# A time mixer's wide VectorE operations in pieces of 256 columns, its scans piece by piece in turn

### What does this kernel compute?

```python
# tok: per image, 1024 queries x 8 heads, each samples a 2x2 patch of 64 channels
q_feat  = bilinear_sample(feature_map, ref[:, :, None, :])[:, :, 0]      # fixed grid
sampled = bilinear_sample(feature_map, ref + off * scale)                # gathered
keys, values = sampled @ W_k.T, sampled @ W_v.T
out = softmax(q . k / sqrt(dh)) . v
# attn: the mixer's recurrence over the 1024 tokens, per channel
def step(carry, kv):
    p, q, o = carry
    no = jnp.maximum(o, u + kt)
    A, E = jnp.exp(o - no), jnp.exp(u + kt - no)
    y = (A * p + E * vt) / (A * q + E)
    no2 = jnp.maximum(w + o, kt)
    A2, E2 = jnp.exp(w + o - no2), jnp.exp(kt - no2)
    return ((A2 * p + E2 * vt, A2 * q + E2, no2), y)
x = x + sr * y @ Wo
x = x + sigmoid(h2 @ Wr_ffn) * (relu(h2 @ Wk_ffn) ** 2 @ Wv_ffn)
# ffn: logits -> argmax expert -> relu(relu(x W1 + b1) W2 + b2)
```

### Which lines change?

Each operation of 1024 columns in the mixer becomes four of 256, and the grid product eight of 4 x 64 columns. A scan's piece starts from the last state of the piece before. The two running sums take turns, a piece of state_q and then a piece of state_p; a piece of the running max takes turns with the difference of the piece before. Arithmetic, slots and the signals to other engines stay: the last piece signals.

```diff
+PIECES = 4
+PIECE = NQ // PIECES
...
+        def piece(c, shift=0):
+            return slice(c * PIECE + shift, (c + 1) * PIECE + shift)
... in grid_corners
-                dve.tensor_tensor(px, px, wt, ALU.mult).then_inc(grid_weighed.sem, 1)
+                for t in range(TILES):
+                    of = slice(4 * t, 4 * t + 4)
+                    last = dve.tensor_tensor(px[:, of, :], px[:, of, :], wt[:, of, :], ALU.mult)
+                last.then_inc(grid_weighed.sem, 1)
... in running_max
-                step(dve.tensor_tensor_scan(state_o[:, 1:NQ + 1], decay[:, 0:1].broadcast_to([P, NQ]), xc[:, :],
-                                            state_o[:, 0:1], ALU.add, ALU.max))
-                dve.scalar_tensor_tensor(hn[:, :], xc[:, :], decay[:, 1:2], state_o[:, 0:NQ],
-                                         ALU.add, ALU.subtract).then_inc(diff_ready.sem, 1)
+                for c in range(PIECES):
+                    n = mark(dve.tensor_tensor_scan(state_o[:, piece(c, 1)], decay[:, 0:1].broadcast_to([P, PIECE]),
+                                                    xc[:, piece(c)], state_o[:, c * PIECE:c * PIECE + 1],
+                                                    ALU.add, ALU.max))
+                    if c > 0:
+                        mark(diff(c - 1))
+                    after(n)
+                diff(PIECES - 1).then_inc(diff_ready.sem, 1)
... in running_sums
-                n = mark(dve.tensor_tensor(xc[:, :], wide[:, 3, :], rs1[:, :], ALU.mult))
-                mark(dve.tensor_tensor_scan(state_q[:, 1:NQ + 1], wide[:, 2, :], wide[:, 3, :],
-                                            state_q[:, 0:1], ALU.mult, ALU.add))
-                after(n)
-                step(dve.tensor_tensor_scan(state_p[:, 1:NQ + 1], wide[:, 2, :], xc[:, :],
-                                            state_p[:, 0:1], ALU.mult, ALU.add))
+                scaled = [mark(dve.tensor_tensor(xc[:, piece(c)], wide[:, 3, piece(c)], rs1[:, piece(c)], ALU.mult))
+                          for c in range(PIECES)]
+                for c in range(PIECES):
+                    first = slice(c * PIECE, c * PIECE + 1)
+                    n = mark(dve.tensor_tensor_scan(state_q[:, piece(c, 1)], wide[:, 2, piece(c)], wide[:, 3, piece(c)],
+                                                    state_q[:, first], ALU.mult, ALU.add))
+                    after(m if c else scaled[c])
+                    m = mark(dve.tensor_tensor_scan(state_p[:, piece(c, 1)], wide[:, 2, piece(c)], xc[:, piece(c)],
+                                                    state_p[:, first], ALU.mult, ALU.add))
+                    after(n)
+                after(m)
... in mixed_sums, and so for its other five products, mixed_exponent, mixed and gate_exponent
-                a = mark(dve.tensor_tensor(hn[:, :], wide[:, 0, :], state_q[:, 0:NQ], ALU.mult))
+                for c in range(PIECES):
+                    a = mark(dve.tensor_tensor(hn[:, piece(c)], wide[:, 0, piece(c)], state_q[:, piece(c)], ALU.mult))
```

More of the change, by code:

```diff
@@ L1103, in running_max, with diff @@
                 dve.wait_ge(gate_r_ready.sem, gate_r_ready.at(it, 2))
-                step(dve.tensor_tensor_scan(state_o[:, 1:NQ + 1], decay[:, 0:1].broadcast_to([P, NQ]), xc[:, :],
-                                            state_o[:, 0:1], ALU.add, ALU.max))
-                dve.scalar_tensor_tensor(hn[:, :], xc[:, :], decay[:, 1:2], state_o[:, 0:NQ],
-                                         ALU.add, ALU.subtract).then_inc(diff_ready.sem, 1)
+                def diff(c):
+                    return dve.scalar_tensor_tensor(hn[:, piece(c)], xc[:, piece(c)], decay[:, 1:2], state_o[:, piece(c)],
+                                                    ALU.add, ALU.subtract)
+                for c in range(PIECES):
[6 more added lines that the diff above has]
+                diff(PIECES - 1).then_inc(diff_ready.sem, 1)
             def running_sums(it):
@@ L1120, in mixed_sums @@
+                after(m)
             def mixed_sums(it):
                 dve.wait_ge(output_gates.sem, output_gates.at(it, 1))
-                a = mark(dve.tensor_tensor(hn[:, :], wide[:, 0, :], state_q[:, 0:NQ], ALU.mult))
-                b = mark(dve.tensor_tensor(rs1[:, :], wide[:, 1, :], rs1[:, :], ALU.mult))
-                c = mark(dve.tensor_tensor(wide[:, 0, :], wide[:, 0, :], state_p[:, 0:NQ], ALU.mult))
-                after(a)
-                d = mark(dve.tensor_tensor(hn[:, :], hn[:, :], wide[:, 1, :], ALU.add))
@@ L1128, in mixed_sums @@
-                after(c)
-                mark(dve.tensor_tensor(wide[:, 0, :], wide[:, 0, :], rs1[:, :], ALU.add))
+                for c in range(PIECES):
+                    a = mark(dve.tensor_tensor(hn[:, piece(c)], wide[:, 0, piece(c)], state_q[:, piece(c)], ALU.mult))
+                for c in range(PIECES):
+                    mark(dve.tensor_tensor(rs1[:, piece(c)], wide[:, 1, piece(c)], rs1[:, piece(c)], ALU.mult))
+                for c in range(PIECES):
+                    b = mark(dve.tensor_tensor(wide[:, 0, piece(c)], wide[:, 0, piece(c)], state_p[:, piece(c)], ALU.mult))
@@ L1130, in mixed_sums @@
+                after(a)
+                for c in range(PIECES):
+                    d = mark(dve.tensor_tensor(hn[:, piece(c)], hn[:, piece(c)], wide[:, 1, piece(c)], ALU.add))
+                after(b)
+                for c in range(PIECES):
+                    mark(dve.tensor_tensor(wide[:, 0, piece(c)], wide[:, 0, piece(c)], rs1[:, piece(c)], ALU.add))
                 after(d)
-                dve.scalar_tensor_tensor(hn[:, :], rs2[:, :], 1.0, hn[:, :],
-                                         ALU.add, ALU.mult).then_inc(quotient_log_arg.sem, 1)
+                for c in range(PIECES):
+                    last = dve.scalar_tensor_tensor(hn[:, piece(c)], rs2[:, piece(c)], 1.0, hn[:, piece(c)],
+                                                    ALU.add, ALU.mult)
@@ L1135, in mixed_exponent @@
+                last.then_inc(quotient_log_arg.sem, 1)
             def mixed_exponent(it):
                 dve.wait_ge(quotient_log.sem, quotient_log.at(it, 1))
-                dve.tensor_tensor(hn[:, :], hn[:, :], relu_r[:, :], ALU.add).then_inc(quotient_exp_arg.sem, 1)
+                for c in range(PIECES):
+                    last = dve.tensor_tensor(hn[:, piece(c)], hn[:, piece(c)], relu_r[:, piece(c)], ALU.add)
+                last.then_inc(quotient_exp_arg.sem, 1)
             def mixed(it):
@@ L1141, in mixed @@
                 dve.wait_ge(quotient.sem, quotient.at(it, 1))
-                dve.tensor_tensor(wide[:, 0, :], wide[:, 0, :], hn[:, :], ALU.mult).then_inc(mixed_ready.sem, 1)
+                for c in range(PIECES):
+                    last = dve.tensor_tensor(wide[:, 0, piece(c)], wide[:, 0, piece(c)], hn[:, piece(c)], ALU.mult)
+                last.then_inc(mixed_ready.sem, 1)
                 if isinstance(it, int) and it == 0:
@@ L1160, in gate_exponent @@
                 dve.wait_ge(gate_log.sem, gate_log.at(it, 2))
-                dve.tensor_tensor(rs2[:, :], rs2[:, :], relu_r[:, :], ALU.add).then_inc(gate_exp_arg.sem, 1)
+                for c in range(PIECES):
+                    last = dve.tensor_tensor(rs2[:, piece(c)], rs2[:, piece(c)], relu_r[:, piece(c)], ALU.add)
+                last.then_inc(gate_exp_arg.sem, 1)
             def add_ffn(it, h):
```

### What did one profiled run look like?

One profiled execution on the slowest core, in us unless ns is written; L12 is line 12 of the kernel. 1 busy time (PEld: TensorE's weight loads), 2 busy tenths in 40 slices (PEclk: granted clock), 3 DMA queues, 4 the chain that ended last, 5 costly groups with the idle time before them and its releaser, 6 DMA issues.

```text
span 3729.2 us, 33872 instructions
## 1 busy us (share of the span) xinstructions
PE 2549.7 (68%) x10680; PEld 1648.7 (44%) x10680; DVE 2323.3 (62%) x3092; ACT 1343.0 (36%) x2326; POOL 2145.8 (58%) x2052
## 2 busy tenths in 40 slices
PE   2556767676586757758676675757667675776788
PEld 2434445444454445434444443434445443444443
DVE  3655767575576757657675666757657675666661
ACT  1323333343333324323342333324333342433364
POOL 5564666566476656656566475646657566566600
PEclk6778888888798888879887897878878888888899
DMA  4232323323233232322323232222322323232300
GB/s 142 75 96 72 96 84 89 88 87 100 74 88 92 87 91 86 98 80 79 93 84 98 72 103 77 85 86 86 94 85 82 92 85 98 81 86 82 84 10 11
DMA packets 139226, 314.68 MB, mean 84 GB/s; under 512 B 68912, under 2 KB 69296, under 8 KB 134960
## 3 DMA queue, kind: packets, MB, share of 16 engines
q0 software_dynamic: 98304, 268.57, 25.0%
q1 hardware_dynamic: 40880, 45.58, 3.7%
HBM read 305.62 MB, written 8.40 MB: 84 GB/s over the span
## 4 chain that ended last, share of the span: by engine, by line
DVE 35%; another core or an unknown queue 31%; PE 16%; issue 12%; ACT 5%; DVEq 0%; DMA 0%; ACTq 0%; SPq 0%
DVE weighed L1044 8%; PE work_ps L472 5%; DVE scores L1079 4%; PE points_ps L513 3%; DVE products L1072 3%; DVE scores L1059 3%; DVE products L1056 2%; PE work_ps L494 2%; PE work_ps L573 2%; PE kv_ps L525 1%; PE work_ps L603 1%; DVE state_p L1117 1%; DVE state_q L1114 1%; DVE state_o L1104 1%
## 5 line engine op out<-in xcount | busy, mean ns | idle before, releaser
L457 POOL DMA_INDIRECT gathered<-pixels,index x2048 | 2145.6, 1048 | 1401.4 <-DVE weighed L1044 732.0
L707 ACT ACTIVATE sampled_t<-points_ps 128x512 f32<-128x512 f32 x256 | 153.3, 599 | 1456.8 <-remote 858.2
L525 PE MATMUL kv_ps<-kv_sb,sampled_t 128*128 128x256 f32 x2048 | 513.0, 405 | 206.9 <-issue 166.9
L513 PE MATMUL points_ps<-c_sb,weighed 128*128 128x128 f32 x4096 | 540.4, 289 | 139.7 <-DVE weighed L1044 126.4
L513 PEld LDWEIGHTS points_ps<-c_sb,weighed 128*128 128x128 f32 x4096 | 503.9, 151 | 253.6 <-DVE weighed L1044 162.1
L1044 DVE TENSOR_TENSOR weighed<-gathered,mix 128x1024 f32<-128x1024 f32 x512 | 600.2, 1213 | 8.2 <-remote 6.5
L525 PEld LDWEIGHTS kv_ps<-kv_sb,sampled_t 128*128 128x128 f32 x2048 | 407.0, 203 | 305.9 <-issue 199.2
L1056 DVE TENSOR_TENSOR products<-kv_ps,queries 128x1024 f32<-128x1024 f32 x128 | 156.1, 1219 | 448.2 <-remote 417.8
L472 PE MATMUL work_ps<-hn,w_sb 128*128 128x512 f32 x544 | 316.1, 705 | 159.5 <-ACT wide L772 106.6
L1072 DVE TENSOR_TENSOR products<-kv_ps,probs 128x1024 f32<-128x1024 f32 x128 | 156.2, 1220 | 368.1 <-ACT probs L712 350.3
L603 PE MATMUL work_ps<-nm,w_sb 128*128 128x512 f32 x544 | 283.0, 602 | 8.3 <-DVE xm L1207 6.0
(11 more groups left out here) (167 smaller groups left out, 3308.9 us busy)
## 6 DMA issues: line engine op xcount, KB each, us to landing
grid_px<-grid SPq DMA_DIRECT2D x32, 1024.0 KB
gathered<-pixels,index POOLq DMA_INDIRECT x2048
out<-rm SPq DMA_DIRECT2D x32, 256.0 KB
w_sb<-weights SPq DMA_DIRECT2D x1, 1984.0 KB, 8.9
moe_hidden<-consts SPq DMA_DIRECT2D x1, 512.0 KB, 9.8
attended<-cls SPq DMA_DIRECT2D x1, 512.0 KB, 11.5
c_sb<-consts SPq DMA_DIRECT2D x1, 192.0 KB, 5.1
w_sb<-weights SPq DMA_DIRECT2D x1, 192.0 KB, 5.1
```

The lines of the kernel that those rows point to most:

```text
L457: pool.indirect_dma_start(gathered[:, n % RING, k * PATCH:(k + 1) * PATCH], None, pixels, bass.IndirectOffsetOnAxis(ap=index[:, n // TILES ...
L513: mm = pe.matmul(points_ps[:, j * P:(j + 1) * P], weighed[:, n % 2, at:at + 2 * C], ident, is_transpose=True, start=(q == 0), stop=(q == 3))
L525: mm = pe.matmul(kv_ps[:, 2 * (n % 2) + j // 2, (j % 2) * 2 * P:(j % 2 + 1) * 2 * P], sampled_t[:, n % 2, j, :], kv_sb[:, :], start=True, ...
```

### What were the times without the change?

| | |
|---|---|
| timed, median of 3 | 2934.29 us |
| profiled execution, its span | 3729.2 us |
| PE, DVE, ACT, POOL busy in it | 2549.7, 2323.3, 1343.0, 2145.8 us |
| gathers on POOL (L457) | 2048, from 0.940 to 3.009 us, median 0.946 us |
| chain that ended last | DVE 35%, unknown queue 31%, PE 16%, issue 12%, ACT 5% |
| TensorE clock granted, mean | 0.841 |

### Did it help?

The edit saved 3.8% of the run time.

The changed kernel takes 2821.66 us (2819.33 to 2822.29, four runs) against 2932.99 us of the kernel before (2930.71 to 2934.55, four runs): a ratio of 0.962, 95% interval 0.9606 to 0.9634, 111 us faster. Its profiled execution spans 2820.3 us, close to the timed runs; in that of before, TensorE stood still for 10 to 20 us at a time, so that its idle times are not those of the timed runs.

A forecast was written before the change was run, and what follows sets the result against it. The prediction took the gathers' descriptor work on POOL as the bound. From the timed 2934 us, 100 to 140 us saved, some 20 us of DVE's starts coming back and the later stages giving back a little more: 2830 us, 2750 to 2930.

The forecast's parts named there:

- POOL's own pace is the time: Gathers on POOL: in the timed run POOL hardly waits for DVE; 2997 us without that wait, close to the timed 2934 us.
- the stretching, a gather's time over its undisturbed 0.946 us, lies at the operations that are cut: POOL's gathers beside the cut DVE operations: 2.86 us beside the state_o scan, 1.97 us among six wide products, undisturbed 0.95 us.
- About 200 us of stretching: All 2048 gathers on POOL: a mean of 1048 ns against 0.95 us undisturbed makes about 200 us of stretching.
- a third to a half remains: Gathers beside the cut operations: each waits for one or two short pieces, so a third to a half of the stretching remains.
- The saving of 100 to 140 us: POOL's gathers: 100 to 140 us saved through less stretching beside the cut operations.
- The price on DVE, 75 us, of which some 20 come back: DVE: 56 more starts at 0.08 us per iteration, some 75 us; most fits into idle time, some 20 us lengthen the run.
- The rival, DVE as the bound: DVE bounds the timed run: 75 us of new starts land on the path, 40 us of gathers saved, 2970 us; slower 0.13.

### Why was the prediction right, and where its steps missed?

The forecast was 2830 us, 2750 to 2930, faster; 2821.66 us came. The main cause is shown: POOL's gathers set the time, and DVE operations with both inputs in SBUF hold a gather up; cut into pieces, they hold it up less (about 61 us over all gathers in place of 175, an estimate worked out below). With the kernel uncut, but one operand of ten of the mixer's wide products and sums moved to PSUM (its values are then others), the time fell from 2939.76 to 2869.11 us, the operations as long as before (1.21 us), the gathers beside them 0.95 us in place of 1.97. The clock granted to TensorE, as a share of full speed, was 0.929 to 0.932 in that kernel's runs and 0.922 to 0.928 in the runs of before beside them, less than 1% apart on average where the time differs by 2.4%, so the clock doesn't explain it. In the changed kernel's runs it was 0.945 to 0.948; there POOL, whose pace is the time, waits 1.5 us in all for DVE.

- **That POOL's own pace is the time.** Right. In seven profiled kernels (the change, its three parts alone, and three trials of its cause) the span less the gathers' busy time is 815 to 823 us, while that busy time goes from 1998.6 to 2095.5 us. With the grid product alone cut, which is close to the kernel before, POOL waits 1.8 us for DVE and DVE's weighing waits 279.0 us for gathered data; in the changed kernel it is 1.5 and 116.1 us.
- **That the stretching, a gather's time over its undisturbed 0.946 us, lies at the operations that are cut.** Right for most of it, and additive: cutting the products alone saved 45.8 us, the scans alone 38.2, the grid product alone 24.1, in sum 108.1 of 111. Products and grid product have no turns to take, so the scans' turns are not the cause; what turns add within the scans' 38.2 us wasn't tried by itself.
- **About 200 us of stretching.** Too large. It was the mean of an execution that spans 3729 us. With 819 us outside the gathers, as above, a timed span of some 2931 us leaves about 2112 us for the gathers, an estimate, and 2048 of them at 0.946 us are 1937: 175 us of stretching before, 61 us after (1998.6 - 1937).
- **That a third to a half remains.** 61 of 175 is 35%, but the reason given, that a gather waits for one or two short pieces, failed, so that the share came out by luck. By the operations that ran beside each stretched gather, an estimate, only some 36 of the 61 us lie beside pieces, of some 180 beside the same operations in the trace of before; the other 25 lie beside operations that the change leaves whole. Pieces of 512 columns took 2820.51 us with the same mean gather of 976 ns. And with four more reductions per iteration on DVE, a gather took 7.9 to 8.6 us, through most of a run of 24 pieces of 256 columns, in 10 of 16 iterations, and the time rose to 2883 us (2856 to 2894). Of 13 gathers there that started 0.34 to 0.36 us after the run of pieces did, 7 were held through it and 6 took 0.95 to 1.23 us. So neither the piece's length nor the moment of the start, as far as the trace shows it, decides whether a gather gets through between two pieces; what does stays open.
- **The saving of 100 to 140 us.** About 114 us (175 - 61) came. A third to a half of 200 us remaining gives 100 to 133 us, so the upper end was added up too high. A stretching 25 us too large and a remaining share taken larger, at its middle, than the 35% that came offset each other: the size is luck, where the place of the saving is not.
- **The price on DVE, 75 us, of which some 20 come back.** The first half is right, 72.3 us more busy time. The second isn't: the part of the span outside the gathers, 821.7 us, is within 7 us of that of kernels with fewer pieces or none, so no more than that came back.
- **The rival, DVE as the bound.** It didn't come. With 78 us more DVE work the changed kernel was slower by 62 us in the median, but its profiled execution shows the time in the gathers: 70.5 us longer, of a span 71.3 us longer.

That two SBUF inputs are the condition agrees with the Trainium skill, page "SBUF — State Buffer", section "Who interferes with whom": a VectorE instruction with two SBUF inputs is in the way of a GpSimd instruction that reads SBUF. The 1.97 us beside SBUF products and 0.95 us beside the same products with a PSUM input bear it out. That section of the Trainium skill also infers that the writing of descriptors isn't held up by such an operation; here the gather as a whole is. And the same page of the Trainium skill, section "Summary: rules for kernel authors", has the second of the two to issue blocked until the first finishes; the gather of 8.6 us was held through most of a run of 24 instructions, which is longer than that, and the measurement decides.

### What carries over to other kernels?

When POOL issues gathers without a pause, compare a gather's mean with its median: the difference times the count is an estimate of what holding the gathers up costs, and timelines of both engines side by side say which of DVE's operations do it. Cut those with two SBUF inputs, or better, let one input lie in PSUM, which took the stretch away whole (0.95 us beside them); don't cut finer than needed, as 512 columns did as much as 256. Look at the longest gather after every change of DVE's order, since a gather that meets a run of pieces can be held for 8 us, and read sums from an execution whose span is near the timed one.

### What was not expected of the hardware?

A gather can be held through most of an unbroken run of short DVE operations (8.60 us, 24 pieces), though in the kernel before, six operations of 1.22 us let one through after every second of them (1.97 us). With 512 columns the opposite: 0.95 us, hardly any hold beside the same products, and it is DVE that gives way a little: the six products take 7.5 us beside gathers and 7.3 in the last iteration, where nothing is gathered. With 256 columns they take 8.1 us in either case.
